# A graph layer's attention: denominators as a quadratic form, heads four abreast, units of 256 nodes

**Profiler page.** The page is one execution under the profiler, slowest core; times in us unless marked ns, Lnnn a source line. Parts: engine busy times, 40 slices in busy tenths (PEclk is TensorE's granted clock), DMA queues, the critical chain, the costliest instruction groups (busy, mean ns, idle before and its releaser), DMA issues. The chain is left out here.

```text
span 1708.9 us, 26460 instructions
## 1 busy us (share of the span) xinstructions
PE 1528.9 (89%) x7494; PEld 886.4 (52%) x7495; DVE 1081.3 (63%) x2151; ACT 639.5 (37%) x1217; POOL 577.1 (34%) x643
## 2 busy tenths in 40 slices
PE   5899998699999999999869999999996099999686
PEld 3344443233333333333356777777774099999632
DVE  5888888256666666666546687878776534444266
ACT  1232222244444444444424545454542022323232
POOL 3000000377777777777500010101012411111274
PEclk9999999699999999999979999999997599999855
DMA  3222222498887888888566676666641487222154
GB/s 104 72 86 86 88 91 71 177 304 263 265 262 252 260 265 264 264 261 261 181 146 148 143 164 160 165 160 163 161 108 66 140 271 252 71 71 71 62 149 133
DMA packets 161527, 285.37 MB, mean 167 GB/s; under 512 B 28712, under 2 KB 94621, under 8 KB 161453
## 3 DMA queue, kind: packets, MB, share of 16 engines
q1 hardware_dynamic: 109596, 143.96, 30.0%
q0 software_dynamic: 42640, 132.14, 24.6%
q10 hardware_dynamic: 9216, 8.39, 1.6%
HBM read 238.71 MB, written 45.69 MB: 166 GB/s over the span
## 5 line engine op out<-in xcount | busy, mean ns | idle before, releaser
L783 POOL DMA_INDIRECT e_hid<-proj_kept,n_src x416 | 396.0, 952 | 410.7 <-issue 405.3
L798 PE MATMUL e_ps_h<-n_w1b,e_attr 128*128 128x512 f32 x832 | 393.6, 611 | 25.9 <-DVE e_hid L910 14.1
L910 DVE TENSOR_TENSOR e_hid<-e_ps_h,e_hid 128x1024 f32<-128x1024 f32 x207 | 252.6, 1223 | 150.8 <-PE e_ps_h L798 98.0
L942 ACT ACTIVATE e_hid<-e_hid 128x1024 f32<-128x1024 f32 x207 | 218.6, 1056 | 296.7 <-DVE e_hid L910 295.1
L798 PEld LDWEIGHTS e_ps_h<-n_w1b,e_attr 128*128 128x128 f32 x832 | 148.1, 190 | 274.0 <-issue 165.1
L1692 POOL DMA_INDIRECT rows_kept<-u_z,u_row x50 | 50.2, 1003 | 415.9 <-DVE u_row L1603 386.5
L1958 ACT ACTIVATE m_hT<-m_ps_h,w_b 128x128 f32<-128x128 f32 x256 | 73.1, 368 | 197.5 <-PE m_ps_h L1919 197.5
L1919 PEld LDWEIGHTS m_ps_h<-m_zT,m_w_tile 128*128 128x128 f32 x1024 | 125.9, 194 | 4.9 <-DVE m_zT L1986 1.7
L1195 PE MATMUL u_ps_h<-u_xT,v_w 128*128 128x128 f32 (+1 forms) x800 | 125.6, 281 | 2.2 <-issue 1.2
L1919 PE MATMUL m_ps_h<-m_zT,m_w_tile 128*128 128x128 f32 x1024 | 126.6, 277 | 1.0 <-DVE m_zT L1986 1.0
L1928 PE MATMUL m_ps_y<-w_w,m_hT 128*128 x512 | 120.9, 379 | 0.0
(11 more groups left out here) (310 smaller groups left out, 1974.4 us busy)
## 6 DMA issues: line engine op xcount, KB each, us to landing
e_attr<-in_attrT SPq DMA_DIRECT2D x34, 768.0 KB
u_head_b<-qT_kept SPq DMA_DIRECT2D x96, 256.0 KB
w_w<-in_ew SPq DMA_DIRECT2D x32, 512.0 KB, 5.7
u_head_a<-qT_kept SPq DMA_DIRECT2D x48, 256.0 KB
m_z<-rows_kept ACTq DMA_DIRECT2D x64, 128.0 KB, 2.1
outs_kept<-m_y POOLq DMA_DIRECT2D x64, 128.0 KB, 2.2
e_hid<-proj_kept,n_src POOLq DMA_INDIRECT x416, 4.2
proj_kept<-a_proj SPq DMA_DIRECT2D x24, 256.0 KB, 2.0
```

The lines of the kernel that those rows point to most:

```text
L783: nc.gpsimd.indirect_dma_start(out=hid[slot][0:r, lane, :], out_offset=None, in_=d["proj"][:, :], in_offset=bass.IndirectOffsetOnAxis(ap=c ...
L798: last = nc.tensor.matmul(ps_h[j][0:r, lane % 2, :], attr[p][:, at:at + r], w1b[:, :], start=True, stop=True)
L910: last = nc.vector.tensor_tensor(hid[slot][:, 2 * j:2 * j + 2, :], ps_h[j][:, :, :], hid[slot][:, 2 * j:2 * j + 2, :], ALU.add)
L942: last = nc.scalar.activation(hid[slot][:, 2 * j:2 * j + 2, :], hid[slot][:, 2 * j:2 * j + 2, :], ACT.Relu)
```

**Starting point.**

| | before |
|---|---|
| median of 3 runs | 1720.09 us (1716.05 to 1723.48) |
| the profiled execution | 1710.87 us, span 1708.9 us |
| TensorE busy | 1528.9 us (89%) |
| VectorE busy | 1081.3 us (63%) |
| ScalarE busy | 639.5 us (37%) |
| GpSimd busy | 577.1 us (34%) |

**Reference program.**

```python
def mix(x, Wqkv, bqkv, Wproj, bproj, temperature):       # on the layer-normed nodes
    scale = float(D) ** 0.25
    qkv = (x @ Wqkv.T + bqkv).reshape(B, N, 3, H, D)
    ...
    v1 = jnp.concatenate([jnp.ones((B, H, N, 1), dtype=v.dtype), v], axis=-1)
    qn = _normalize(q) * (scale * temperature)
    kn = _normalize(k) * scale
    vN = v1 / N
    kv_mod = jnp.einsum('bhni,bhnj,bhne->bhije', kn, kn, vN)
    kv = jnp.einsum('bhnd,bhne->bhde', kn, vN)
    vsum = jnp.sum(vN, axis=-2)[:, :, None, :]
    y = A * jnp.einsum('bhni,bhnj,bhije->bhne', qn, qn, kv_mod) + scale ** 2 * Bc * jnp.einsum('bhnd,bhde->bhne', qn, kv) + scale ** 4 * Cc * vsum
    y_norm, y = (y[..., :1], y[..., 1:])
    y = y / y_norm
    return out @ Wproj.T + bproj

def gnn(...):
    e = jnp.maximum(concat([x[row], edge_attr]) @ W1 + b1, 0.0) @ W2 + b2
    s, cnt = segment_sum(e, col), segment_sum(1, col)
    agg = s / jnp.maximum(cnt, 1.0)[:, None]
    ...                                    # MLP of [x, agg, u], residual, layer norm

x = x + gnn(xn, ...) + mix(xn, ...)
x = x + ffn(layernorm(x))                  # 16 experts, 2 for each node
```

**Change tried.** Denominators: the column of ones goes, so a head's values are 32 columns and four heads stand side by side in one bank, in the node stage's sums and in the update stage's products. The denominator of a node becomes a quadratic form of its query: the keys' own 32 x 32 product matrix (`gram`, block-diagonal for four heads, from a wider tail sum) times the query, plus a linear term, times the query, summed over each head by a small matmul (`per_head`). Units: a step attends four heads for 256 nodes instead of two heads for 512; a tile is finished two steps after its MLP. The kept queries are stored so that four heads of 256 nodes are contiguous. Queries are scaled on ScalarE (eight instructions) and their far products made on GpSimd, no longer on VectorE. The value bias is no longer added to the sums at the start of the edge stage but through the output projection into the final shift. The edge counts are read onto 25 partitions, inverted once, and spread per tile by a matmul. In the node stage the order on VectorE and TensorE is changed (keys before `W1`).

```diff
# node stage
@@ keys, on VectorE
-                    nc.vector.tensor_tensor(qk[p][0:r, :, 0:HD], raw[0:r, :, :],
-                                            norm[0:r, :].unsqueeze(2).to_broadcast([r, 2 * H, HD]), ALU.mult).then_inc(qk_ready, 1)
...
+                    nc.vector.tensor_tensor(kv[p][0:r, :, 0:HD], raw[0:r, H:2 * H, :],
+                                            norm[0:r, H:2 * H].unsqueeze(2).to_broadcast([r, H, HD]), ALU.mult).then_inc(k_ready, 1)
...
@@ on ScalarE
+                    for h in range(H):
+                        last = nc.scalar.activation(qs[p][0:r, h, 0:HD], raw[0:r, h, :], ACT.Copy, scale=norm[0:r, h:h + 1])
+                    last.then_inc(q_scaled, 1)
...
@@ on GpSimd
+                    nc.gpsimd.tensor_tensor(qs[p][0:r, :, FAR:FAR + HQ], qs[p][0:r, :, 0:HQ], qs[p][0:r, :, HQ:HD], ALU.mult).then_inc(q_far, 1)
...
@@ sums, on TensorE
                     for h in range(H):
-                        if h == H // 2:
+                        if h == PER:
                             between()
+                        at = HD * (h % PER)
+                        nc.tensor.matmul(ps_s[h // PER][at:at + HD, :], kv[p][0:r, h, TW:KW], feat[p][0:r, h, :],
+                                         start=False, stop=False, skip_group_check=True)
+                    for h in range(H):
                         at = TW * (h % 2)
-                        nc.tensor.matmul(ps_s[h // 2][at:at + VW, :], v1[p][0:r, h, 0:VW], feat[p][0:r, h, :],
-                                         start=False, stop=False, skip_group_check=True)
-                    for j in range(H // 2):
-                        last = nc.tensor.matmul(ps_tail[:, j * VN:(j + 1) * VN], qk[p][0:r, H + 2 * j:H + 2 * j + 2, :].rearrange("n h e -> n (h e)"),
-                                                v1[p][0:r, 2 * j:2 * j + 2, :], start=False, stop=False, skip_group_check=True)
+                        last = nc.tensor.matmul(by_pair(ps_tail)[at:at + TW, h // 2, :], kv[p][0:r, h, 0:TW], kv[p][0:r, h, :],
+                                                start=False, stop=False, skip_group_check=True)
                     last.then_inc(feat_used, 1)
...
# edge stage
             one_hot(0, 0, G)
-            if first:
-                add_value_bias()
...
# update stage
-FIN = 4
-PAIRS = H // 2
+FIN = 2
+KEEP = 4
 WIDE = FIN * P
...
@@ on TensorE
+                    pe.wait_ge(s["inverse_made"], 1)
+                    nc.tensor.matmul(ps_inv[:, 0:r], c["ident"][0:NT, t:t + 1].to_broadcast([NT, P]), counts[:, 0:r], start=True, stop=True).then_inc(s["agg_done"], 1)
...
+                def start_inner(g):
+
+                    p, w = g % 2, width_of(g)
+                    pe.wait_ge(tail_in[p], loads_of(g, 3, 3))
+                    if g:
+                        pe.wait_ge(s["inner_made"], g)
+                        pe.wait_ge(s["o_done"], min(g, NU))
+                    nc.tensor.matmul(ps_i[:, 0:w], c["gram"][:, g % 2, :], plain[p][:, 0:w], start=True, stop=True, skip_group_check=True).then_inc(s["inner_done"], 1)
...
@@ attend
-                    nc.tensor.matmul(ps_a[p][:, :], c["tail_sums"][:, j, :], tail[p][:, :], start=True, stop=False, skip_group_check=True)
+                    for k in range(2):
+                        nc.tensor.matmul(ps_a[p][k * TW:(k + 1) * TW, 0:w], c["tail_sums"][:, g % 2 * 2 + k, :], tail[p][:, k, 0:w],
+                                         start=True, stop=False, skip_group_check=True)
                     for b in range(FB):
-                        for k in range(2):
-                            last = nc.tensor.matmul(ps_a[p][k * TW:k * TW + VW, :], c["sums"][:, b, 2 * j + k, :], head_b[2 * p + k][:, b, :],
+                        pe.wait_ge(s["heads_made"], 2 * g + b // 2 + 1)
+                        for h in range(PER):
+                            last = nc.tensor.matmul(ps_a[p][h * HD:(h + 1) * HD, 0:w], c["sums"][:, b, g % 2 * PER + h, :], head_b[p][:, b, h, 0:w],
                                                     start=False, stop=(b == FB - 1), skip_group_check=True)
...
@@ turn_y
+                    for at in range(2):
+                        p, n0 = (t % 2, at * P) if t < NU else (at, 0)
+                        nc.tensor.transpose(ps_y[0:r, at, :, :], yT[p][:, n0:n0 + r], c["ident"][:, :])
+                        last = nc.tensor.matmul(ps_d[units[-1] % 2][0:r, at, :], inner[p][:, n0:n0 + r], c["per_head"][:, :], start=True, stop=True)
...
@@ on VectorE
+                    nc.vector.scalar_tensor_tensor(inner[p][:, 0:w], ps_i[:, 0:w], c["linear"][:, g % 2:g % 2 + 1], plain[p][:, 0:w],
+                                                   ALU.add, ALU.mult).then_inc(s["inner_made"], 1)
...
-                    link(nc.vector.tensor_scalar(cnt[:, 0:r], counts, 1.0, None, ALU.max))
-                    link(nc.vector.reciprocal(cnt[:, 0:r], cnt[:, 0:r]))
...
+                invert()
                 mean(0)
```

More of the change, by code:

```diff
@@ L52 @@
 VN = 96
-PW = VN // 2
+KW = TW + HD
+QUADS = 2
+PER = H // QUADS
 ONE = HD + HQ - 1
@@ L201, in _ @@
                 nc.gpsimd.memset(c["zeros"][:, :], 0.0).then_inc(filled, 1)
-                pool.wait_ge(filled, 4)
+                pool.wait_ge(filled, 5)
+                for k in range(PER):
+                    nc.gpsimd.memset(c["per_head"][k * HD:(k + 1) * HD, k:k + 1], 1.0).then_inc(masks_made, 1)
+                pool.wait_ge(masks_made, PER)
                 nc.gpsimd.affine_select(out=c["ident"][:, :], in_=c["ident"][:, :], compare_op=ALU.not_equal,
@@ L285, in node_phase @@
         proj = [l.sb(f"proj{p}", [P, HID]) for p in range(2)]
-        v1 = [l.sb(f"v1{p}", [P, H, PW]) for p in range(2)]
         feat = [l.sb(f"feat{p}", [P, H, NF]) for p in range(2)]
-        qk = [l.sb(f"qk{p}", [P, 2 * H, TW]) for p in range(2)]
+        kv = [l.sb(f"kv{p}", [P, H, KW]) for p in range(2)]
+        qs = [l.sb(f"qs{p}", [P, H, TW]) for p in range(2)]
         qT = [l.sb(f"qT{p}", [P, H // 2, P]) for p in range(2)]
@@ L367, in _, with store_qT @@
                 sp.dma_start(sharp[:, 0:H], rows(a["temperature"], P, H)).then_inc(weights_in, 16)
-                sp.dma_start(c["bv_all"][:, :], rows(a["bqkv"], P, D, 2 * D)).then_inc(weights_in, 16)
-                def store_qT(t, n, p, r):
+                with nc.allow_non_contiguous_dma(reason="a bias as two columns"):
+                    sp.dma_start(c["bv"][:, :], a["bqkv"][2 * D:3 * D].rearrange("(k f) -> f k", f=P)).then_inc(weights_in, 16)
+                def store_qT(n, i, p, r):
                     sp.wait_ge(qT_ready, n)
                     carry_wait(sp, c["carrier_sp"])
-                    sp.dma_start(d["qT"].rearrange("(c k) n -> k c n", c=H // 2)[:, :, bass.ds(t * P, r)], qT[p][:, :, 0:r]).then_inc(qT_stored[p], 16)
+                    for k in range(2):
+                        sp.dma_start(d["qT"][:, bass.ds(i, 1), :, k, p, 0:r].rearrange("f b j n -> f (b j) n"), qT[p][k * TW:(k + 1) * TW, :, 0:r]).then_inc(qT_stored[p], 16)
                 def body(t, i, p, r, nr):
@@ L444, in keys @@
                     nc.vector.tensor_tensor(proj[p][0:r, :], ps_p[0:r, :], b1_all[0:r, :], ALU.add).then_inc(p_ready, 1)
[L445 to L448, removed]
+                    if more:
+                        spread(t + 2, i + 1, p, tile_rows(t + 2))
                     dve.wait_ge(sq_ready, t + 1)
                     nc.vector.tensor_reduce(ssq[0:r, :], sq[0:r, :, :], X, ALU.add).then_inc(ssq_ready, 1)
+                    if more:
+                        gather_spread(t + 2, i + 1, p, tile_rows(t + 2))
                     dve.wait_ge(norm_ready, t + 1)
@@ L467, in keys @@
                     link.end()
[L469 to L472, removed]
+                for p in range(2):
+                    spread(p, 0, p, P)
+                    gather_spread(p, 0, p, P)
+                    centre(p, 0, p, P)
                 dve.wait_ge(weights_in, 96)
@@ L478, in body @@
                     more = known_before(t, NT - 2)
[L480 to L484, removed]
+                    keys(t, i, p, r, more)
                     if more:
@@ L488, in _ @@
                 each_tile(dve, body)
-                for j in range(H // 2):
[L490 to L493, removed]
+                for g in range(QUADS):
+                    dve.wait_ge(quad_ready, g + 1)
+                    nc.vector.tensor_copy(roll[g][:, :].rearrange("e (b u i) -> e b u i", b=FB, u=LINES), rolled(quad[g])).then_inc(roll_ready, 1)
+                dve.wait_ge(gram_read, 1)
+                for k in range(2):
+                    at = k * TW
+                    last = nc.vector.tensor_scalar(c["tail_sums"][at:at + TW, :, k * HD:(k + 1) * HD], by_pair(ps_tail)[at:at + TW, :, TW:KW],
+                                                   tail_scale[at:at + TW, :], None, ALU.mult)
+                last.then_inc(sums_read, 1)
+                dve.wait_ge(sums_read, 1)
             @block.scalar
@@ L582, in _ @@
```

(124 more changed lines are left out.)

483 lines of the change are left out of this document (215 added, 268 removed).

**Estimate beforehand.** The prediction took TensorE to set the pace in the node and update stages, so only its queue or the drains count. Savings of 27 + 4 + 25 + 5 - 3 + 1 = 59 us gave 1661 us, range 1632 to 1696.

**Effect.** The kernel now needs 3.1% more time.

The changed kernel takes 1772.53 us (1766.93 to 1777.2, 4 runs), beside 1718.07 us before (4 runs): ratio 1.0311, interval 1.027 to 1.0352, slower. Its profiled execution has a span of 1769.8 us, 60.9 us above the 1708.9 of before.

A forecast was written before the change was run, and what follows sets the result against it.

The forecast's parts named there:

- its premise that only what shortens TensorE's own queue, or the drains, can count: Node and update stages: TensorE sets the pace, busy 57.6 of 60 us and 128.2 of 130.
- The way to end slower: Attention products stay at 3.5 us a step, added matmuls cost 1.2, node tile holds at 10: 1740 us; chance of slower 0.07.
- Update stage, 1.0 us a step and 25 in all: Update stage: cheaper products, tail product and transposes, less the added matmuls, save net 1.0 us a step, 25 us in all.
- the products: Update stage: 3.6 us a step falls to an estimated 2.2, as 32 instructions of half the length, four abreast.
- The additions: Update stage, per step: inner product adds about 0.5 us, per-head sums 0.4, spread inverse 0.3.
- The tail product: Update stage: the tail product loses 0.5 us a step.
- the transposes of `y`: Update stage: two transposes lose 0.3 us a step.
- Node stage, 27 us: Node stage: TensorE saves 1.2 us a tile, VectorE must follow; 1.1 us taken for 25 tiles, 27 us.
- the tail sums: Node stage: the tail sums double in number, costing about 0.4 us a tile.
- 27 + 4 + 1: Node stage 27 us, two quads in place of four pairs at its end 4, edge stage's value bias removed at most 1.
- the 3 us forecast: Start of the update stage: the new start, with counts read back first, costs 3 us.
- the 5 us for finishing two tiles in place of four: Drain of the update stage: it finishes two tiles instead of four, saving 5 us.

**Why the prediction was wrong.**

The forecast was 1661 us (range 1632 to 1696), 59 us faster; measured were 1772.53 us, about 54 us slower. The main cause is none of the computing the forecast added up. The change also relaid the kept queries in HBM. The tail loads of each update step, which bring the 64 kept rows of two heads each onto the 128 partitions, thereby got a source whose first dimension is 2 (`ap=[[WIDE, 2], [row, TW], [1, w]]`) where it had been a plain run of 128 rows. With these loads alone given as halves of 64 rows, the same bytes to the same places, the changed kernel took 1680.14 us: 92 us of its time hang on their shape (87 by the ratios to the kernel before, which was measured again). Put into the kernel before, the narrow shape, there together with runs of half the length, cost 31 us (1745.57 beside 1714.25).

How it costs so much. The trace shows the DMA share falling in each step to 2 tenths of the sixteen engines at some 100 GB/s and then to 1 tenth at 45 GB/s, and SyncE standing 12.2 us in the issue of the two loads and 3.5 in the store behind them. The next step's loads stand behind these in SyncE's queue and start late, ScalarE waits for them (30.8 us in 150), VectorE for ScalarE (37.4), and TensorE for `z` (16.5); with the tail loads in halves these waits are 5.8, 14.4 and none. The step takes 20.5 us in place of 17.35, and TensorE, now idle in parts of it, is granted 0.96 of full clock over 130 us where it had 1.00.

An estimate of the busiest engines, if a load runs on as many engines as its source's first dimension says, up to sixteen: each of two engines carries half of the two 128 KB tail loads, a quarter of the 512 KB `head_a` (four shifted copies of the query rows) and of the 128 KB `plain` (the query rows of four heads), whose sources begin with a 4, and a sixteenth of the rest: 128 + 128 + 32 + 104 = 392 KB a step. Over the last 22 steps a step takes 19.9 us, which is 19.7 KB per us. In the kernel before with the narrow tail it would be 360 KB in 18.2 us, 19.8 KB per us. That two kernels with different computing come to one rate speaks for these engines' bytes as what sets the step. With the tail loads in halves the 280 KB would need 14.2 us, and the step is TensorE's own 16.0. The Trainium skill, DMA: Bandwidth & Descriptors, section "Why a DMA increments its semaphore by 16 and not by 1", has the rule: a transfer is split over the largest number up to 16 that divides the slowest dimension, other than 1, of both sides. By that rule 128 rows give sixteen engines, 64 give sixteen, and 2 beside 128 partitions give two. The trace agrees with it: 1 tenth of the engines at the end of each step, and 180 GB/s in place of 143 once the loads begin with 64.

The step of the prediction that failed is its premise that only what shortens TensorE's own queue, or the drains, can count. The forecast priced no load at all, and a transfer engine was not among its limits; the loads set a step of 20.5 us, where with the tail loads alone in another shape it is 16.8. The way to end slower that it named was another. Its half on the update stage did not happen: 256-column instructions were to be paced by their weight loads and the attention products to stay at 3.5 us a step, and they took 1.94 us. Its half on the node stage nearly did: VectorE and ScalarE were to hold a tile at 10 us, and it takes 9.8.

The terms, one by one:

- Update stage, 1.0 us a step and 25 in all. With every load wide the step fell from 17.35 to 16.0 us, so 1.35 a step and 32 us over 24 steps. Some 7 us of that are the first two steps (43.1 to 36.3 us); over the other 22 a step fell from 17.0 to 15.8. Read with all loads wide and TensorE at full clock, the products took 1.9 us (2.2 forecast, 3.6 before). The additions were dearer than the 1.2 us forecast, about 1.65: the inner product 0.60, the per-head sums 0.57 and the spread inverse 0.48 us. The tail product lost the 0.5 us forecast (1.10 to 0.65), and the transposes of `y`, for which 0.3 us less was forecast, hardly moved (0.60 to 0.56). These groups give 0.5 us a step and the step gained 1.2; where the rest comes from was not taken apart.
- Node stage, 27 us. The pitch of the feature products fell from (294.5 - 42.4) / 24 = 10.5 us to (278.7 - 43.7) / 24 = 9.8, so 0.7 a tile and 17 us. TensorE gave more than the 1.2 us forecast (57.6 / 60 x 10.5 = 10.1 us busy a tile before, 51.4 / 60 x 9.8 = 8.4 after), partly because the tail sums, priced at 0.4 us more, came out cheaper: 16 a tile at 9.7 / 176 us each are 0.9 us, where 8 at 10.2 / 72 were 1.1. But TensorE is no longer the limit. It waits 14.1 of 100 us for ScalarE's normalized tile `a_xn`, and ScalarE 24.2 for VectorE's shift before it. VectorE is busy 52.2 of 60 us, and its operations fell only from 692 to 425 and from 425 to 292 ns, 0.4 us a tile. From the start to the first summed one-hot of the edge stage, which also holds the drain between the stages and the removed value bias, the change gained 339.6 - 317.0 = 22.6 us, where 27 + 4 + 1 were forecast.
- Start and drain of the update stage. From the last summed one-hot to the first aggregate it was 15.5 us and is 18.9: the 3 us forecast. From the last aggregate to the first expert tile it was 87.1 us, is 83.5 in the changed kernel, and 90.8 with all loads wide, so the 5 us for finishing two tiles in place of four are not confirmed.

What the shape of the tail loads does not explain is small. With `head_a` and `plain` wide as well the kernel went from 1680.14 to 1668.43 us: the first two steps of the update stage became 14 us shorter, the others 4 us in all, and the drain 7 us longer. Padding the row pitch of the kept queries gave nothing (1778.93 us), so the layout in HBM as such is not at fault. Left open is whether SyncE's order had a part beside the two engines' bytes: the narrow loads were never issued from another queue.

**What to carry to other kernels.**

When a change relays data in memory, write down for each load how the first dimension of its source and of its destination changed, before adding up the computing. Loads whose source begins with 4 cost little here while TensorE had enough to do (16.0 us a step with them, 15.8 without), but 14 us in the first two steps of the stage, where TensorE waits for the loads, and with two loads that begin with 2 on top they were part of what set every step. Issue such a load as pieces that each begin with 32 or 64 rows, as was enough here. Two signs in the profile gave the case away: an issuing queue with durations of several microseconds, and a DMA share that falls to one or two tenths in each period.

**What the runs showed of the hardware that was not expected.**

- The issue of a load can hold up its queue for microseconds: a tail load's issue that takes 0.54 us in the kernel before takes up to 10 us in the changed one, and 12.2 for two, though SyncE waits there for no other engine. In pieces of 64 rows its median is 0.60 us. The store behind the narrow loads, with another shape, takes 3.5 us in place of 0.4.
- A step can be slowed by its transfers at a mean DMA share of only 0.53: the kernel with all loads wide moves 181 GB/s at a share of 0.75 in the same stretch of time, where the changed one moves 143.
- GpSimd takes 2956 ns for a product of 128 x 128 elements (its spans are rough in this profile); VectorE takes 292 for one of the same size. GpSimd still waits 67.8 of 100 us for ScalarE there. ScalarE's eight scalings take 306 ns each, 2.4 us a tile.

The row of this product, and that of ScalarE's eight scalings a tile, from the groups of the changed kernel's node stage, 120 to 220 us:

```profile
L379 POOL TENSOR_TENSOR a_qs<-a_qs 128x128 f32<-128x128 f32 x10 | 29.6, 2956 | 67.8 <-ACT a_qs L591 67.8
L591 ACT ACTIVATE a_qs<-a_raw,a_norm 128x32 f32<-128x32 f32 x85 | 19.0, 306 | 0.0
```
